# Four graph layers in one kernel: logit and maximum steps alternate in layer 1, squares are summed on ScalarE and steps are interleaved in layer 3

## The chip, the core and the metric

The kernel runs on one core of a Trainium2 chip. A core has five engines with a queue each: TensorE (PE in the profile), VectorE (DVE), ScalarE (ACT), GpSimd (POOL) and SyncE (SP, which here only starts DMAs). Each engine takes its instructions in the order in which they are written, and an instruction can wait for a semaphore that another engine counts up. The metric is the device time of one execution in microseconds, the median of three runs.

## The reference

Four graph layers work on 12,500 nodes of 64 features and 212,500 edges, each behind a layer norm and a ReLU, with the result added to `x`. Layers 1 and 3 are attention layers: a logit for each edge, a softmax over the edges that end in one node, and the weighted sum of rows. In the numbering of the change, layer 1 is the first block and layer 3 the third one.

```python
# layer 1 (h = relu(layernorm(x)); bias added at the end)
x_l, x_r = h @ W_l, h @ W_r
e = leaky_relu(x_l[src] + x_r[dst], 0.2) @ att
p = exp(e - segment_max(e, dst)[dst])
out = segment_sum(p / segment_sum(p, dst)[dst] * x_l[src], dst) + bias
# layer 2: y = segment_sum(w * h[dst], src)
# layer 3: x = [h[src], h[dst], edge_attr]
q = x @ Wq + bq
t = layer_norm(relu(x @ W0 + b0), g0, beta0)
t = layer_norm(relu(t @ W1 + b1), g1, beta1)
logits = relu(t @ Wf + bf)               # then the same softmax and sum, with rows q
# layer 4: x @ W_self.T + b_self + segment_sum(w * h[src], dst) @ W_neigh.T + b_neigh
```

## The kernel before

The kernel first sorts the edges by their end node (about 2.9 ms, VectorE). Sorted edges are cut into 1760 steps of up to 128 edges, all of one block of 128 nodes. Four steps are a group, so each edge stage handles 440 groups.

**One group in layer 1** (`softmax_edges`). SyncE loads its edge records (`win`), GpSimd gathers the rows of the sending nodes (`rows`). VectorE makes from the node numbers a mask `neg`, 0 where edge and node belong together and a huge negative number elsewhere (`lo` at L714, masks at L729). TensorE turns it (`turn_one_hots`, L651), ScalarE copies the result into `hotT` (L617). TensorE expands the receiving nodes' rows (`add_rows`, L672), VectorE works out the logits in four instructions (`logits`, L739 to L747). ScalarE adds the logits to the masks (`mask_logits`, L609), TensorE turns that (`turn_logits`, L658), VectorE takes the maxima (L752), carries them from step to step with a scan (L757) and takes two differences (L760, L762). TensorE hands the maxima to the edges (`peaks_of_edges`, L680), which are negated into `nme` (L767, on VectorE). ScalarE takes the exponentials of the logits (`exp_logits`, L629) and of the corrections (`exp_peaks`, `cc`, L622). TensorE sums the weighted rows (`sums`, L644), and VectorE adds them to the running sums `acc` (L726).

**What sets the order.** A helper, `pipelined` (and `mlp_pipelined` for layer 3), writes each engine's queue from a list of pairs, a lag and a step. In turn t an engine does, in the order of the list, the step with lag 4 for group t-4, the one with lag 0 for group t, and so on. Nothing else decides the order: an engine whose next instruction waits does nothing else. Turns of different engines are tied by semaphores alone. `after(engine, semaphore, value)` is such a wait; where it says `g.c + 1` it asks for this group's result, with `g.c` for that of the group before, with `g.c - 1` for that two groups back. Most results have one buffer in PSUM or two in SBUF, so many waits ask that an older group has been read. Three of them matter here. `sums` of group g waits until VectorE has added up group g-1 (`sum_link`). The scan of group g waits for `cc` of group g-2. `turn_logits` of g waits for the maxima of g-1.

**Layer 3** (`mlp_nodes` for the nodes themselves, 25 groups, and `mlp_edges` for the edges, 440 groups) has the same softmax behind a two-stage network. There VectorE adds the gathered rows (`add_gathered`, L1335 and L1336), TensorE turns and multiplies (`mlp_turn0`, `mlp_first`), ScalarE squares (L1050), VectorE sums the squares (L1056), makes variances (L1080), GpSimd takes a power as a first guess of the inverse root (L1087), VectorE refines it in three instructions (`newton`, L1095 to L1097) and scales (`mlp_t`, L1105). A second such stage follows (`mlp_turn1`, `mlp_second`, squares at L1147, sums at L1062, `mlp_logit`). The variances of both stages, of groups three apart, are made together. The maxima (L1341), the scan (L1346), the negated maxima (L1356) and the sums (L1364) are as in layer 1; `add_rows` is at L1260 and L1262, `peaks_of_edges` at L1282, `sums` at L1292, the exponentials at L1225.

## Time and profile before

| what | us |
|---|---|
| median of three runs | 16019.66 (16000.08 to 16032.69) |
| the profiled execution | 16004.08, its span 16002.1 |
| TensorE busy | 8515.2 (53%) |
| VectorE busy | 9891.0 (62%) |
| ScalarE busy | 4445.9 (28%) |
| GpSimd busy | 9255.8 (58%) |
| edges of layer 1 | about 2920 to 5630 |
| edges of layer 2 and their sums | about 5777 to 8830 |
| nodes of layer 3 | about 8884 to 9040 |
| edges of layer 3 | about 9046 to 13360 |
| edges of layer 4 | about 13500 to 15735 |

No engine is busy all the time, and the shares over the whole span mix stages with different limits. So the useful reading is by stage and, since each stage repeats the same turn 440 times, by turn: its length, what each engine does in it, and which idle time stands before which instruction. A timeline row gives the start, the time from the start to the end of the row (of several like instructions, where it says so), and in brackets the engine's idle time before it with what ended it. TensorE's clock is granted at one of two levels, 2.4 GHz (1.00 in the profile) and 1.2 GHz (0.50); a value between them is a mean over a stretch with both.

### The profile page before, as it was taken

The page shows a single profiled execution, that of the slowest core. Times are in us where ns is not written, and L with a number is a line of the kernel's source. Part 1 is how long each engine was busy: PE and PEld are TensorE (multiplying, and loading weights), DVE is VectorE, ACT ScalarE, POOL GpSimd, SP SyncE. Part 2 cuts the span into 40 slices and gives each one's busy share as a digit, 9 for nine tenths or more (in the row PEclk, how much of TensorE's full clock was granted, in tenths as well). Part 3 has the DMA queues.
Part 4 walks back from the last instruction along what each step waited for, and adds up shares of the span by engine and source line. Part 5 has one row for each costly group of instructions (what it writes and reads, how often), then busy time and mean ns, then how long its engine had stood idle before and what let it go on. Part 6 is the DMA issues. An engine that isn't in the chain of part 4 may idle for free. (4 is left out here: it accounts for less than half of the span.)

```text
span 16002.1 us, 296513 instructions
## 1 busy us (share of the span) xinstructions
PE 8515.2 (53%) x49436; PEld 7455.5 (47%) x49437; DVE 9891.0 (62%) x37607; ACT 4445.9 (28%) x17066; POOL 9255.8 (58%) x9200
## 2 busy tenths in 40 slices
PE   1000000577777734444477788888888883333334
PEld 1000000477777734444467566666666663333333
DVE  9999996577777743333356666666666665444441
ACT  1022221355555511111100344444444441000001
POOL 0177777666666647777700355555555553777771
PEclk9999999888888855555589888888888885555555
DMA  0000000111111311111133111111111112111112
GB/s 16 11 15 14 15 15 14 26 29 29 29 29 29 28 29 34 34 34 34 33 82 92 49 31 32 32 32 32 31 32 32 32 32 31 27 28 27 28 27 23
DMA packets 1531813, 492.02 MB, mean 31 GB/s; under 512 B 1300270, under 2 KB 1419878, under 8 KB 1531470
## 3 DMA queue, kind: packets, MB, share of 16 engines
q0 software_dynamic: 279040, 306.31, 9.3%
q1 hardware_dynamic: 1252430, 182.60, 7.6%
q14 instruction: 306, 2.51, 0.1%
q8 instruction: 37, 0.61, 0.0%
HBM read 393.00 MB, written 98.20 MB: 31 GB/s over the span
## 5 line engine op out<-in xcount | busy, mean ns | idle before, releaser
L548 POOL DMA_INDIRECT recd_dram<-rec,pos_st x1680 | 1701.2, 1013 | 1209.7 <-ACT pos_st L471 696.5
L595 POOL DMA_INDIRECT rows<-xl_dram,win x1760 | 1676.3, 952 | 989.3 <-DMA win<-recd_dram 513.1
L804 POOL DMA_INDIRECT recs_dram<-rows,place x1760 | 1729.6, 983 | 713.4 <-issue 511.7
L958 POOL DMA_INDIRECT rows<-h_dram,win x1760 | 1667.3, 947 | 729.2 <-issue 535.0
L1192 POOL DMA_INDIRECT rows<-a_dram,win x1760 | 1697.8, 965 | 492.1 <-issue 484.6
L651 PE MATMUL bank<-identb,shared 128*128 128x128 bf16 x1760 | 192.5, 240 | 3010.4 <-DVE shared L729 3007.6
L971 PE MATMUL bank<-rows,ph 128*128 128x64 f32 x3520 | 853.6, 424 | 1531.9 <-DMA rows<-h_dram,win 1531.9
L1087 POOL TENSOR_TENSOR guess<-var,half 128x8 f32<-128x8 f32 x471 | 782.7, 1662 | 1471.4 <-DVE var L1080 1471.3
L651 PEld LDWEIGHTS bank<-identb,shared 128*128 128x128 bf16 x1760 | 119.6, 105 | 3034.5 <-issue 3032.9
L971 PEld LDWEIGHTS bank<-rows,ph 128*128 128x128 f32 x3520 | 783.9, 328 | 1601.6 <-issue 1601.6
L987 DVE TENSOR_SCALAR ph<-iota,lo,win 128x128 f32<-128x128 f32 x1760 | 506.1, 350 | 885.0 <-PE bank L971 884.9
L380 DVE TENSOR_TENSOR_SCAN acc<-acc,shared 128x168 int32<-128x168 uint8 x1980 | 1012.0, 552 | 0.0
L852 DVE TENSOR_TENSOR lo<-win,b 128x4 f32<-128x4 f32 x440 | 72.3, 164 | 1499.6 <-DMA win<-recd_dram 1499.6
L629 ACT ACTIVATE ph<-eh,nme 128x128 f32<-128x128 f32 x1760 | 562.5, 390 | 1289.7 <-DVE nme L767 1289.7
L830 PE MATMUL bank<-identb,shared 128*128 128x128 bf16 x1760 | 257.6, 301 | 1224.7 <-DVE shared L856 1224.4
L843 PE MATMUL bank<-tab,shared 128*128 x3520 | 864.0, 427 | 46.5 <-DVE rows L865 41.6
L843 PEld LDWEIGHTS bank<-tab,shared 128*128 128x128 f32 x3520 | 783.8, 328 | 155.3 <-issue 155.1
L1262 PEld LDWEIGHTS bank<-tab,shared 128*128 128x128 f32 x3520 | 690.4, 275 | 300.4 <-issue 300.4
L465 ACT ACTIVATE rec<-attr_in 128x48 f32<-128x48 f32 x560 | 136.7, 244 | 2272.5 <-DMA recd_dram<-rec,pos_st 1756.1
L830 PEld LDWEIGHTS bank<-identb,shared 128*128 128x128 bf16 x1760 | 153.2, 127 | 1294.6 <-issue 1294.5
L1364 DVE SCALAR_TENSOR_TENSOR acc<-acc,cc,bank 128x65 f32 x1760 | 496.0, 282 | 388.9 <-issue 184.5
L898 PE MATMUL bank<-shared,ph 128*128 128x128 f32 x4160 | 618.2, 301 | 196.9 <-DVE acc L923 145.1
(257 smaller groups left out, 25397.5 us busy)
## 6 DMA issues: line engine op xcount, KB each, us to landing
win<-recd_dram SPq DMA_DIRECT2D x5280, 10.5 KB, 1.7
shared<-recs_dram SPq DMA_DIRECT2D x520, 134.0 KB, 2.1
rows<-xl_dram,win POOLq DMA_INDIRECT x1760
recs_dram<-rows,place POOLq DMA_INDIRECT x1760
rows<-a_dram,win POOLq DMA_INDIRECT x1760
win<-recs_dram SPq DMA_DIRECT2D x1760, 1.5 KB
rows<-h_dram,win POOLq DMA_INDIRECT x1760
recd_dram<-rec,pos_st POOLq DMA_INDIRECT x1680
```

Source lines behind the costliest of these rows:

```text
L380: v.tensor_tensor_scan(o.run, o.same[:, 0:cc], o.same[:, 0:cc], o.base[:, ds(b, 1)], ALU.add, ALU.bypass).then_inc(s.rank_link[key], 1)
L548: pool.indirect_dma_start(k.recd_dram, bass.IndirectOffsetOnAxis(ap=k.pos_st[:, half, c:c + 1].bitcast(U32), axis=0), k.rec[:, half, c, :] ...
L595: pool.indirect_dma_start(k.rows[:, g.at, i, columns], None, k.xl_dram, bass.IndirectOffsetOnAxis(ap=k.win[:, g.at, i, 0:1].bitcast(U32), ...
L629: last = a.activation(k.ph[:, g.two, i, :], k.eh[:, g.at % 4, i, :], ACT.Exp, bias=k.nme[:, g.two, i:i + 1])
L804: pool.indirect_dma_start(k.recs_dram, bass.IndirectOffsetOnAxis(ap=k.place[:, g.at, i:i + 1].bitcast(U32), axis=0), k.rows[:, g.at, i, 0: ...
L843: last = pe.matmul(z_p(g.two)[:, i, :], k.hotT[:, g.at, i, :], k.tab[:, ds(b, 1), 0:D].rearrange("p a d -> p (a d)"), start=True, stop=True)
L898: last = pe.matmul(k.bank[g.at][:, 0:P], k.ph[:, g.two, i, :], k.seg[:, g.at, i * RECS:i * RECS + P], start=i == 0, stop=i == SEG - 1)
L958: pool.indirect_dma_start(k.rows[:, g.at, i, 0:D], None, table, bass.IndirectOffsetOnAxis(ap=k.win[:, g.at, i, 0:1].bitcast(U32), axis=0)) ...
L971: last = pe.matmul(sum_p(g)[:, i, :], weighted[:, g.two, i, :], k.rows[:, g.at, i, 0:D], start=True, stop=True)
L1087: pool.tensor_tensor(k.guess[:], k.var[:], k.half[:], ALU.pow).then_inc(s.guess_done, 1)
L1192: pool.indirect_dma_start(k.rows[:, g.at, i, 0:2 * D], None, k.a2_dram, bass.IndirectOffsetOnAxis(ap=k.win[:, g.at, i, 0:1].bitcast(U32), ...
L1262: last = pe.matmul(bank[0][:, i * 2 * D:(i + 1) * 2 * D], k.hotT[:, g.at, i, :], k.tab[:, ds(b, 1), :].rearrange("p a d -> p (a d)"), star ...
```

## The change

In layer 1 the negation of the maxima goes from VectorE to ScalarE. VectorE's `logits` (lag 2) and `peaks` (lag 4) become one step, `logits_and_peaks`, whose instructions alternate, and it stands ahead of `add_sums_and_one_hots` in the list. On TensorE `turn_one_hots` goes from the head of the list to its end, and on ScalarE `copy_one_hots` too, behind `mask_logits`. The lags and the waits inside the steps are those of before.

In layer 3 the sums of squares are no longer taken by VectorE: ScalarE squares each step's 64 columns apart, in four instructions in place of one, and each adds up its squares as it goes (`accum_out`). The negation goes to ScalarE here too. Masks alternate with the scan and the differences, additions to `acc` with the three refining instructions. The second stage's variances come one turn earlier (lag 5 in place of 6), and so do the logits' masks, the maxima, the exponentials and the sums. `me_p` moves to another PSUM bank, with two new waits (`sq_done`, and `nme_done` in `second`), and TensorE does `add_rows` ahead of `peaks_of_edges`.

```diff
-            pipelined(a, z, layer, [((6,), exp_peaks), ((5,), exp_logits), ((0,), copy_one_hots), ((2,), mask_logits)])
+            def minus_peaks_of_edges(g):
+                after(a, s.me_done, g.c + 1)
+                after(a, s.ph_done, g.c - 1)
+                a.activation(k.nme[:, g.two], me_p, ACT.Copy, scale=-1.0).then_inc(s.nme_done, 1)
+
+            pipelined(a, z, layer, [
+                ((5,), minus_peaks_of_edges), ((6,), exp_peaks), ((5,), exp_logits), ((2,), mask_logits),
+                ((0,), copy_one_hots)])
...
             pipelined(pe, z, layer, [
-                ((0,), turn_one_hots), ((6,), sums), ((1,), load_blocks), ((3,), turn_logits), ((1,), add_rows),
-                ((4,), peaks_of_edges)])
+                ((1,), load_blocks), ((6,), sums), ((3,), turn_logits), ((1,), add_rows), ((4,), peaks_of_edges),
+                ((0,), turn_one_hots)])
...
-            pipelined(v, z, layer, [
-                ((7,), load_blocks), ((7, 0), add_sums_and_one_hots), ((4,), peaks), ((5,), minus_peaks_of_edges),
-                ((2,), logits)])
+            def logits_and_peaks(new, old):
+
+                if old:
+                    after(v, s.ehT_done, old.c + 1)
+                    v.tensor_reduce(k.ms[:, old.two], mx_p, AX, ALU.max).then_inc(s.ms_done, 1)
+                    before, now = k.peak[:, ds(old.n * G, G)], k.peak[:, ds(old.n * G + 1, G)]
+                    fresh = k.fresh[:, ds(old.n * G, G)]
+                if new:
+                    after(v, s.gathered[new.at], loaded(new))
+                    after(v, s.z_done, new.c + 1)
+                    t = k.tmp.rearrange("p (g d) -> p g d", g=G)
+                    v.tensor_tensor(t, z_p(new.two)[:, :, 0:D], k.rows[:, new.at, :, columns], ALU.add).then_inc(s.z_added, 1)
+                if old:
+                    after(v, s.cc_done, old.c - 1)
+                    after(v, s.ms_done, old.c + 1)
+                    v.tensor_tensor_scan(now, fresh, k.ms[:, old.two], k.peak[:, ds(old.n * G, 1)], ALU.add, ALU.max
+                                         ).then_inc(s.now_done, 1)
+                if new:
+                    after(v, s.z_added, new.c + 1)
+                    v.scalar_tensor_tensor(k.lr, k.tmp, 0.2, k.tmp, ALU.mult, ALU.max).then_inc(s.lr_done, 1)
+                if old:
+                    after(v, s.now_done, old.c + 1)
+                    v.tensor_tensor(k.dp[:], before, fresh, ALU.add).then_inc(s.dp_done, 1)
+                if new:
+                    after(v, s.lr_done, new.c + 1)
+                    v.tensor_tensor(t, k.lr.rearrange("p (g d) -> p g d", g=G), rows_of(k.attw[:], G),
+                                    ALU.mult).then_inc(s.att_done, 1)
+                if old:
+                    after(v, s.dp_done, old.c + 1)
+                    v.tensor_tensor(k.dd[:, old.two], k.dp[:], now, ALU.subtract).then_inc(s.dd_done, 1)
+                if new:
+                    after(v, s.att_done, new.c + 1)
+                    v.tensor_reduce(k.e[:, new.at], t, AX, ALU.add).then_inc(s.e_done, 1)
+
+            pipelined(v, z, layer, [((2, 4), logits_and_peaks), ((7,), load_blocks), ((7, 0), add_sums_and_one_hots)])
...
-    after(a, s.ss_done[0], m)
-    hc = k.bank[5 + two].rearrange("p (g d) -> p g d", g=G)[:, :, D:2 * D]
-    a.activation(k.sq0[:], hc, ACT.Square).then_inc(s.sq_done[0], 1)
...
-def mlp_sums0(v, k, m):
-    s = k.s
-    after(v, s.sq_done[0], m + 1)
-    v.tensor_reduce(k.ss[:, 0], k.sq0[:], AX, ALU.add).then_inc(s.ss_done[0], 1)
...
+    after(a, s.var_done, dev.n0 + g.n - 1)
+    hc = k.bank[5 + g.two].rearrange("p (g d) -> p g d", g=G)[:, :, D:2 * D]
+    for i in range(G):
+        last = a.activation(k.sq0[:, i, :], hc[:, i, :], ACT.Square, accum_out=k.ss[:, g.two, 0, i:i + 1])
+    last.then_inc(s.sq_done[0], 1)
...
-    me_p = bank[3][:, 3 * P:3 * P + G]
-    dev = Deviations(k, first, first + 3)
+    me_p = bank[7][:, 3 * P:3 * P + G]
+    dev = Deviations(k, first, first + 2)
...
             mlp_pipelined(a, z, [
-                ((2,), lambda g: mlp_copy0(a, k, first + g.n)), ((5,), lambda g: mlp_square1(a, k, g.two, first + g.n)),
-                ((7,), mask_logits),
+                ((2,), lambda g: mlp_copy0(a, k, first + g.n)), ((5,), lambda g: mlp_square1(a, k, dev, g)),
+                ((6,), mask_logits), ((7,), minus_peaks_of_edges), ((7,), exp_logits),
                 ((4,), lambda g: mlp_copy1(a, k, first + g.n)),
-                ((0,), copy_one_hots), ((2,), lambda g: mlp_square0(a, k, g.two, first + g.n)), ((8,), exp_logits),
-                ((8,), exp_peaks)])
+                ((0,), copy_one_hots), ((2,), lambda g: mlp_square0(a, k, dev, g)), ((7,), exp_peaks)])
...
-                after(pe, s.nme_done, g.c, alone=True)
+                after(pe, s.sq_done[1], first + (min(g.n + 3, z.NG) if isinstance(g.n, int) else g.n + 3), alone=True)
...
+            def second(g):
+                after(pe, s.nme_done, g.c - 2, alone=True)
+                mlp_second(pe, k, first + g.n)
+
             mlp_pipelined(pe, z, [
-                ((1,), load_blocks), ((9,), sums), ((8,), peaks_of_edges), ((1,), add_rows),
-                ((4,), lambda g: mlp_turn1(pe, k, first + g.n, first + z.NG)),
-                ((0,), turn_one_hots), ((2,), lambda g: mlp_first(pe, k, g.two, first + g.n)), ((7,), turn_logits),
-                ((1,), turn_rows), ((4,), lambda g: mlp_second(pe, k, first + g.n))])
+                ((1,), load_blocks), ((8,), sums), ((1,), add_rows),
+                ((4,), lambda g: mlp_turn1(pe, k, first + g.n, first + z.NG)), ((7,), peaks_of_edges),
+                ((0,), turn_one_hots), ((6,), turn_logits), ((2,), lambda g: mlp_first(pe, k, g.two, first + g.n)),
+                ((1,), turn_rows), ((4,), second)])
...
+            def one_hots_and_peaks(new, old):
...
+                if old:
+                    after(v, s.ehT_done, old.c + 1)
+                    v.tensor_reduce(k.ms[:, old.two], mx_p, AX, ALU.max).then_inc(s.ms_done, 1)
...
+                for i in range(G):
+                    if new:
+                        mask = v.tensor_scalar(k.neg[:, new.at, i, :], k.iotab[:], k.lo[:, new.two, i:i + 1], NEG,
+                                               ALU.not_equal, ALU.mult)
+                    if old and i < 3:
+                        next(steps)
...
+            def sums_and_newton(old, g0, g1):
...
+                steps = dev.newton(v, g0, g1) if g0 or g1 else None
+                for i in range(G):
+                    if old:
+                        after(v, s.sum_link, old.c * G + i)
+                        v.scalar_tensor_tensor(nodes[i + 1], nodes[i], k.cc[:, old.two, i:i + 1], sum_p[:, i, :],
+                                               ALU.mult, ALU.add).then_inc(s.sum_link, 1)
+                    if steps and i < 3:
+                        next(steps)
...
             mlp_pipelined(v, z, [
-                ((0,), one_hots), ((3,), lambda g: mlp_sums0(v, k, first + g.n)),
-                ((6,), lambda g: mlp_sums1(v, k, g.two, first + g.n)), ((3, 6), lambda g0, g1: dev.variances(v, g0, g1)),
-                ((1,), add_gathered), ((8,), minus_peaks_of_edges), ((9,), load_blocks), ((9,), add_sums),
-                ((3, 6), lambda g0, g1: dev.newton(v, g0, g1)), ((3,), lambda g: mlp_t(v, k, g.two, first + g.n)),
-                ((6,), lambda g: mlp_logit(v, k, g.two, k.e[:, g.at], first + g.n)), ((7,), peaks)])
+                ((0, 7), one_hots_and_peaks), ((3, 5), lambda g0, g1: dev.variances(v, g0, g1)), ((8,), load_blocks),
+                ((1,), add_gathered), ((8, 3, 5), sums_and_newton), ((3,), lambda g: mlp_t(v, k, dev, g)),
+                ((5,), lambda g: mlp_logit(v, k, dev, g, k.e[:, g.at]))])
```

TensorE in layer 1, before: one turn's end and the next one's beginning (L680 peaks of edges, L651 turned masks, L644 sums, L658 turned logits, L672 expanded rows).

```order
L680 MATMUL bank<-peak,shared 128x1 x4
L651 MATMUL bank<-identb,shared 128x128 x4
L644 MATMUL bank<-rows,ph 128x128 x4
L86 TENSOR_LOAD steps
L658 MATMUL bank<-ident,eh 128x128 x4
L672 ISA
L672 MATMUL bank<-tab,shared 128x128
L672 ISA
```

TensorE in layer 1, after, one turn (L651 sums, L665 turned logits, L679 expanded rows, L687 peaks of edges, L658 turned masks).

```order
L651 MATMUL bank<-rows,ph 128x128 x4
L665 MATMUL bank<-ident,eh 128x128 x4
L679 ISA
L679 MATMUL bank<-tab,shared 128x128
L679 ISA
L679 MATMUL bank<-tab,shared 128x128
L679 ISA
L679 MATMUL bank<-tab,shared 128x128
L679 ISA
L679 MATMUL bank<-tab,shared 128x128
L687 MATMUL bank<-peak,shared 128x1 x4
L658 MATMUL bank<-identb,shared 128x128 x4
```

Before, the turned masks were the first thing behind the peaks and stood ahead of the sums; now a turn begins with the sums and ends with the turned masks.

ScalarE in layer 1, before (L617 copies the turned masks, L609 adds logits to masks, L622 `cc`, L629 exponentials).

```order
L622 ACTIVATE cc<-dd 128x4
L629 ACTIVATE ph<-eh,nme 128x128 x4
L617 ACTIVATE shared<-bank 128x512
L609 ACTIVATE eh<-shared,e 128x128 x4
L622 ACTIVATE cc<-dd 128x4
```

ScalarE in layer 1, after (L636 is the negation).

```order
L617 ACTIVATE shared<-bank 128x512
L636 ACTIVATE nme<-bank 128x4
L622 ACTIVATE cc<-dd 128x4
L629 ACTIVATE ph<-eh,nme 128x128 x4
L609 ACTIVATE eh<-shared,e 128x128 x4
L617 ACTIVATE shared<-bank 128x512
```

The copy of the turned masks now stands directly ahead of the negation and of `cc`; before, the four instructions of L609 stood between the copy and `cc`, and there was no negation.

TensorE in layer 3, before (L1292 sums, L1282 peaks of edges, L1260 and L1262 expanded rows).

```order
L86 TENSOR_LOAD steps
L1292 MATMUL bank<-rows,ph 128x65 x4
L1282 MATMUL bank<-peak,shared 128x1 x4
L1260 MATMUL bank<-wqe,atT 128x512
L1262 ISA
L1262 MATMUL bank<-tab,shared 128x128
```

TensorE in layer 3, after (L1296 sums, L1265 and L1267 expanded rows, L1114 `mlp_turn1`, L1287 peaks of edges).

```order
L1296 MATMUL bank<-rows,ph 128x65 x4
L1265 MATMUL bank<-wqe,atT 128x512
L1267 ISA
L1267 MATMUL bank<-tab,shared 128x128
L1267 ISA
L1267 MATMUL bank<-tab,shared 128x128
L1267 ISA
L1267 MATMUL bank<-tab,shared 128x128
L1267 ISA
L1267 MATMUL bank<-tab,shared 128x128
L1114 MATMUL bank<-ident,t 128x128 x2
L1287 MATMUL bank<-peak,shared 128x1 x4
```

The peaks of edges have moved behind the expanded rows and the first turning of the second stage.

## Rows read from the trace of the kernel before

**Rows 1.** Windows, one stage each: stretch, its length, busy us (instructions) per engine, TensorE clock.
```profile
2920.00:5630.00 2710.00, 2070.80 (x14080) 1962.22 (x14080) 2104.25 (x7924) 1374.28 (x4422) 1688.02 (x1773) 0.82 0.20 29
5777.00:8020.00 2243.00, 1109.62 (x5249) 931.85 (x5248) 711.68 (x3487) 395.77 (x1306) 1711.12 (x1742) 0.50 0.17 34
...
9046.00:13360.00 4314.00, 3493.94 (x20675) 2934.48 (x20673) 2629.78 (x11031) 2057.09 (x7039) 2431.17 (x2200) 0.84 0.16 32
```

**Rows 2.** One line each: count, min/median/max ns, first and last start in us.
```profile
L767 DVE TENSOR_SCALAR nme<-bank x440: 146/163/164, 2964.9 to 5622.7; 128x4 f32<-128x4 f32 x147
...
L1364 DVE SCALAR_TENSOR_TENSOR acc<-acc,cc,bank x1760: 280/282/286, 9105.8 to 13347.3; 128x65 f32 x196
```

**Rows 3.** Timeline, layer 1, at full clock: start us, us, engine, line, operation, [idle before, releaser].
```profile
4001.30 0.16 DVE L714 TENSOR_TENSOR lo<-win,b 128x4 f32<-128x4 f32 x1 [0.45 <-issue]
...
4003.02 0.28 DVE L726 SCALAR_TENSOR_TENSOR acc<-acc,cc,bank 128x65 f32 x1
...
4003.72 0.38 PE L651 MATMUL bank<-identb,shared 128*128 128x128 bf16 x4 [0.73 <-DVE shared L729]
...
4004.16 1.13 PE L644 MATMUL bank<-rows,ph 128*128 128x128 f32 x8
4004.40 0.23 DVE L757 TENSOR_TENSOR_SCAN peak<-fresh,peak,ms 128x4 f32 x1 [0.34 <-DVE ms L752]
...
4004.94 0.16 DVE L767 TENSOR_SCALAR nme<-bank 128x4 f32<-128x4 f32 x1
4005.05 0.42 DVE L739 TENSOR_TENSOR sq<-bank,rows 128x256 f32<-128x256 f32 x1
...
4005.57 0.63 PE L658 MATMUL bank<-ident,eh 128*128 128x128 f32 x4 [0.28 <-issue]
...
4006.32 0.57 ACT L617 ACTIVATE shared<-bank 128x512 f32<-128x512 bf16 x1
4006.43 0.42 DVE L747 TENSOR_REDUCE e<-sq 128x4 f32<-128x256 f32 x1
...
4006.93 0.95 PE L680 MATMUL bank<-peak,shared 128*128 x8
4007.31 0.16 DVE L714 TENSOR_TENSOR lo<-win,b 128x4 f32<-128x4 f32 x1 [0.46 <-issue]
...
4008.07 0.19 ACT L622 ACTIVATE cc<-dd 128x4 f32<-128x4 f32 x1
```

**Rows 4.** Timeline, layer 1, its first passes, at half clock.
```profile
2969.73 2.02 PE L644 MATMUL bank<-rows,ph 128*128 128x128 f32 x8
...
2971.55 1.06 PE L658 MATMUL bank<-ident,eh 128*128 128x128 f32 x4
...
2972.40 1.91 PE L672 MATMUL bank<-tab,shared 128*128 x8
...
2979.74 1.71 PE L680 MATMUL bank<-peak,shared 128*128 128x1 f32 x8
...
2981.53 0.59 PE L651 MATMUL bank<-identb,shared 128*128 128x128 bf16 x4
```

**Rows 5.** Waits of layer 3, 9200 to 13200 us: us in total, times, longest.
```profile
DVE hs L1335 <- PE bank L1262: 746.1, 370, 3.7
...
PE bank L1292 <- ACT ph L1225: 327.4, 349, 1.2
PE bank L1282 <- DVE peak L1346: 322.2, 316, 1.6
```

**Rows 6.** Groups by line, layer 3, same stretch: busy us, mean ns, idle before.
```profile
L1087 POOL TENSOR_TENSOR guess<-var,half 128x8 f32<-128x8 f32 x410 | 681.9, 1663 | 1280.4 <-DVE var L1080 1280.4
...
L1056 DVE TENSOR_REDUCE ss<-sq 128x4 f32<-128x256 f32 x409 | 168.5, 412 | 0.0
...
L1050 ACT ACTIVATE sq<-bank 128x256 f32<-128x256 f32 x410 | 157.1, 383 | 120.0 <-PE bank L1040 99.6
```

**Rows 7.** Timeline, layer 3: one pass's exponentials on ScalarE.
```profile
11000.78 1.26 ACT L1225 ACTIVATE ph<-eh,nme 128x128 f32<-128x128 f32 x4
```

173 lines of the change are left out of this document (72 added, 101 removed).

## The prediction

> **What bounds the kernel now.** I read the windows by stage first. In the edges of layer 1 VectorE is busy for 2104 of 2710 us, more than any other engine, and TensorE's granted clock is 0.82 in the mean; in the edges of layer 3 TensorE is busy for 3494 of 4314 us at 0.84, and nothing else comes near [rows 1]. The first and last starts of a line that runs once in a turn give the length of a turn: (5622.7 - 2964.9)/439 = 6.05 us in layer 1, and (13347.3 - 9105.8)/439 = 9.66 us in layer 3, from the line that runs four times a turn [rows 2]. Everything below is worked out for one turn and multiplied by 439. The timeline of one turn of layer 1 then shows VectorE without a real pause: what idles is 0.46 us ahead of `lo`, where block numbers are loaded, and 0.34 us between the maxima and the scan [rows 3]. TensorE has finished its turn by 4007.88 (L680 ends) and only waits for the next masks. So in layer 1 VectorE's own queue is the bound, and its waits for others are nothing. In layer 3 the waits tell: in 410 turns VectorE waits 746 us for the expanded rows, TensorE 322 us for the scan and 327 us for the exponentials [rows 5]. That is a ring: rows, VectorE's turn, scan, peaks of edges, rows again.
>
> **Layer 1, what is taken off VectorE.** The negation goes (0.11 us from start to start, 4004.94 to 4005.05), the 0.34 us before the scan are covered by the addition now between them (0.42 us), and some small gaps go: about 0.5 us in a turn of 6.05 [rows 3]. If all else stayed covered, that would be worth 439 x 0.5 = 220 us.
>
> **Layer 1, what is not covered any more.** The order was turned round without the lags. I follow the waits. In turn t VectorE ends with the additions to `acc` for group t-7 and the masks of t. TensorE's turn t begins with `sums` of t-6, which waits for just those additions (`sum_link`, one PSUM buffer). Only behind it come `turn_logits` of t-3, `add_rows` of t-1, `peaks_of_edges` and, last, `turn_one_hots` of t. ScalarE ends its turn t with `copy_one_hots` of t, which needs that; the negation and `cc` of group t-5 come behind the copy. And VectorE's turn t+1 now begins with the maxima of t-3, which need `turn_logits` of t-3, and goes on to the scan of t-3, which waits for `cc` of t-5. Before, VectorE had the additions and masks of the next turn to do while TensorE worked, so the maxima that it met next were a turn old. Now VectorE, TensorE and ScalarE stand in one ring, one behind the other, once a turn. The ring's length is the new turn:
>
> - From the last addition (ends 4003.30) to the start of `sums`: 0.42 us were seen to TensorE's next start, but with the last mask in it; I take 0.3.
> - TensorE: `sums` to `peaks_of_edges`, 4004.16 to 4006.93 = 2.77, less 0.28 for the gap ahead of L658, where the register load stood that now comes first; then 0.95 and 0.38 (L651). 3.82.
> - ScalarE's copy, 0.57 and 0.04 to begin. 0.61.
> - Negation and `cc`, two instructions on four columns, of which `cc` takes 0.19 and they overlap. 0.25.
> - To the scan, as seen after the maxima. 0.34.
> - Scan to the end of L747, 4004.40 to 4006.85 = 2.45, less 0.11 for the negation and 0.42 for L739, which comes before the scan. 1.92.
> - The gap ahead of `lo`. 0.46.
> - `lo` to the end of the last addition, 4001.30 to 4003.30. 2.00.
>
> The sum is 9.70 us at full clock [rows 3]. TensorE's part changes with its clock. At half clock the five blocks take 2.02, 1.06, 1.91, 1.71 and 0.59 us; the first three starts stand 1.82 and 0.85 apart, and the next two blocks overlap by about 0.2 and 0.15 as at full clock, so the part is 1.82 + 0.85 + 1.71 + 1.56 + 0.59 = 6.53 in place of 3.82 [rows 4]. The turn is then 12.41.
>
> Between 9.70 and 12.41 I must choose. At full clock TensorE would be busy for 3.8 of 9.7 us, 40%; at half clock for 6.5 of 12.4, 53%. The stage next to it, layer 2, has TensorE busy for 1110 of 2243 us, 49%, and never gets more than 0.50 [rows 1]. That speaks for the half clock. Against it, TensorE's work comes in one block of over 6 us with no pause in it, and the clock may rise within it. I take 11.7 and keep both ends. 439 x (11.7 - 6.05) = +2480 us; the ends are +1602 and +2792.
>
> The Trainium skill, TensorE: Matmul & The Clock Gate, section Part 1: The HAM clock gate, says that "the default state is throttled, and activity releases the throttle". By that rule a ring that leaves TensorE idle for over half of a turn would be at the half clock for most of it, +2792 and not +1602; this case's trace agrees, with 0.50 at 49% busy and 0.82 in layer 1 [rows 1].
>
> **Layer 3.** VectorE loses two sums of squares, 0.41 us each, and the negation; ScalarE gets the negation and eight squares of 64 columns for two of 256, 0.38 us each [rows 6]. An accumulating activation does not occur in this trace. One of 64 columns costs at least a quarter of the 0.38, 0.10, and its nearest row is a 128-column exponential, four of which take 1.26 us, 0.31 each [rows 7]; with the accumulator's unknown share I allow twice that, 0.63. I take 0.25, near the exponential, since the column count is half of it. ScalarE is busy for 2057/4314 x 9.66 = 4.6 us a turn; less 0.77, plus 0.19 and 8 x 0.25, it is 6.0, within 4.8 and 9.1. Only the upper end would reach the turn's length.
>
> The Trainium skill, ScalarE: Activation LUTs, section What ACT_TABLE_LOAD costs, gives an ACTIVATE with immediate scale and bias as 186 ns + 0.833 per column, neighbours overlapping by 93; by the page 64 columns are an estimated 239 ns, 146 apart, and ScalarE would stand at 5.2 us. The trace agrees for 256 columns, 383 ns against 399 [rows 6]; by it the squares hide, which lowers the chance of the second rival.
>
> The ring of layer 3 is opened. `add_rows` now stands ahead of `peaks_of_edges`, so VectorE's addition need no longer wait until the scan and the peaks are through. I looked for a ring as in layer 1: here the scan's group is served by logits turned a whole turn before, `cc` is two turns old at the scan, and the new wait of `peaks_of_edges` asks for squares that ScalarE does at the head of the same turn. None closes within a turn. What bounds it then is TensorE: 3494/4314 x 9.66 = 7.8 us busy a turn at the clock granted now [rows 1], and 6.6 if it were all at full clock (7.8 x 0.84). The idle part is 9.66 - 7.8 = 1.8 us, of which the three waits of rows 5 explain 1.6 on TensorE's side (649/410) and of the same ring. I leave 0.7 for gaps between steps and for waits that remain, since the block before `sums` still needs VectorE's last addition: 8.5 us. GpSimd's power, 1.66 us [rows 6], lies behind the variances and ahead of the refinement as before, and of VectorE's 5.9 us a turn (2630/4314 x 9.66) 4.9 are left, so even in a row these make 6.6, below 8.5. 439 x (8.5 - 9.66) = -509. The ends are 7.6, if the clock rises too (-904), and 9.66 (0). The 25 groups of the nodes, 156 us in all, change by a few us at most; I count nothing.
>
> **Sum.** 16004 + 2480 - 509 = 17975 for an execution like the profiled one, which was 16 us below the median: 17,990.
>
> **The rivals.** (1) *The same ring at full clock.* A block of TensorE work without a pause keeps the clock up, as in layer 1 today, 0.82 [rows 1]. Turn 9.70: 16020 + 1602 - 509 = 17,110. Against it stands layer 2 at 0.50. (2) *Layer 3 gains nothing or loses*, because eight accumulating squares on ScalarE cost 0.6 each and make it the bound (9.1 us, with its waits some 9.9): 16020 + 2480 + 105 = 18,600. For it: ScalarE's steps are now linked to each other through `sq_done` and `nme_done`. Against it: the 128-column row. (3) *Not slower.* The ring of layer 1 does not close, because the maxima and the scan that VectorE meets in a turn were served a turn earlier than I read from the lags. Then VectorE's 0.5 us count, and 16020 - 220 - 509 = 15,290. The point from which it decides is one turn of lag: if `turn_logits` and `cc` of the scan's group are done when VectorE ends its masks, nothing waits. The lists of steps say that they aren't.
>
> **How the numbers follow.** The forecast has a chance of 0.58, rival 1 0.20, rival 2 0.17, rival 3 0.05. The range takes in both ends of the clock in layer 1 with most of layer 3: from 16,850 (9.70, with layer 3 near 8) to 18,850 (12.4, with layer 3 near 9.7). Rival 3 is left out. A run of this kernel tells 0.2%, 32 us, from no change. Faster by more than that is rival 3 alone, 0.04 and 0.01 for a tie in which a half-closed ring eats just the gain; slower 0.95.
>
> **What would show it.** In layer 1: a turn of 9.7 to 12.4 us, with VectorE idle ahead of the maxima for about 2 us (released by TensorE's L665) and ahead of the scan for 2 us and more (released by ScalarE's `cc`); TensorE idle for over 4 us ahead of `sums`, released by VectorE's additions; a granted clock nearer 0.5 than 0.8. VectorE's idle share would rise to about half. In layer 3: a turn near 8.5, no wait of the expanded rows for the scan, accumulating squares of 0.2 to 0.3 us. I am wrong if layer 1's turn stays at 6 us, if the scan isn't released by ScalarE, or if ScalarE has no idle time in layer 3.

## The result and the profile after

| | before | changed |
|---|---|---|
| median, us | 16015.85 (16000.08 to 16032.69, four runs) | 17283.62 (17261.18 to 17304.58, four runs) |
| ratio | | 1.0791, interval 1.0772 to 1.081 |
| span of the profiled execution | 16002.1 | 17302.5 |
| turn of layer 1 | 6.04 | 10.15 |
| turn of layer 3 | 9.66 | 8.48 |
| turns of layers 2 and 4 | 5.11, 5.07 | 5.11, 5.08 |

The changed kernel is slower, by 1268 us where 1970 were forecast. The lengths of turns are read as before, from the first and last starts of a line. Of the changed kernel, `lo` of layer 1 (once a turn) and the additions of layer 3 (four times a turn), which answer to [rows 2]; columns: count, min/median/max ns, first and last start.

```profile
L721 DVE TENSOR_TENSOR lo<-win,b x440: 150/163/185, 2947.2 to 7404.3; 128x4 f32<-128x4 f32 x147
...
L1381 DVE SCALAR_TENSOR_TENSOR acc<-acc,cc,bank x1760: 269/281/287, 10917.9 to 14643.6; 128x65 f32 x196
```

(7404.3 - 2947.2)/439 = 10.15 us and (14643.6 - 10917.9)/439 = 8.49 us; the same reckoning on `lo` of layer 3 gives 8.48, which is used below. So layer 1 costs 439 x (10.15 - 6.04) = +1805 us and layer 3 gives 439 x 1.18 = 517 back: together +1288 of the 1300 us by which the span grew.

The windows of these two stages, in the changed kernel (stretch, length, busy us and instructions of PE, PEld, DVE, ACT, POOL, then TensorE's granted clock), answer to [rows 1]:

```profile
2920.00:7460.00 4540.00, 2207.43 (x14080) 2141.88 (x14080) 1982.29 (x7501) 1436.78 (x4869) 1689.31 (x1775) 0.67 0.11 17
10890.00:14690.00 3800.00, 3224.19 (x20592) 2618.16 (x20590) 2047.64 (x9750) 2493.51 (x13605) 2415.22 (x2182) 0.90 0.17 37
```

In layer 1 no engine is busy for half of the time any more: TensorE for 2207 of 4540 us, VectorE for 1982. The page's groups of the changed kernel say who waited for whom (busy us, mean ns, idle before and its releaser):

```profile
L651 PE MATMUL bank<-rows,ph 128*128 128x128 f32 x3520 | 900.2, 437 | 2288.7 <-DVE acc L733 2287.9
...
L617 ACT ACTIVATE shared<-bank 128x512 f32<-128x512 bf16 x440 | 262.8, 597 | 2819.2 <-PE bank L658 2819.2
L745 DVE TENSOR_REDUCE ms<-bank 128x4 f32<-128x512 f32 x440 | 304.2, 691 | 1317.2 <-PE bank L665 1317.2
```

The three waits are the ring: the sums wait for the additions, 5.2 us a turn; ScalarE's copy waits for the turned masks; VectorE's maxima wait for the turned logits, 3.0 us a turn. The timeline of one turn of layer 1 in the changed kernel shows the ring link by link; it answers to [rows 3].

```profile
4006.50 0.28 DVE L733 SCALAR_TENSOR_TENSOR acc<-acc,cc,bank 128x65 f32 x1
...
4007.04 2.05 PE L651 MATMUL bank<-rows,ph 128*128 128x128 f32 x8 [5.21 <-DVE acc L733]
4008.88 1.06 PE L665 MATMUL bank<-ident,eh 128*128 128x128 f32 x4
...
4009.73 1.27 PE L679 MATMUL bank<-tab,shared 128*128 x8
4009.97 0.69 DVE L745 TENSOR_REDUCE ms<-bank 128x4 f32<-128x512 f32 x1 [3.02 <-PE bank L665]
4010.84 0.95 PE L687 MATMUL bank<-peak,shared 128*128 x8
...
4011.65 0.38 PE L658 MATMUL bank<-identb,shared 128*128 128x128 bf16 x4
4012.07 0.60 ACT L617 ACTIVATE shared<-bank 128x512 f32<-128x512 bf16 x1 [6.40 <-PE bank L658]
...
4012.62 0.21 ACT L622 ACTIVATE cc<-dd 128x4 f32<-128x4 f32 x1
...
4013.01 0.23 DVE L756 TENSOR_TENSOR_SCAN peak<-fresh,peak,ms 128x4 f32 x1 [1.48 <-ACT cc L622]
...
4014.08 0.42 DVE L773 TENSOR_REDUCE e<-sq 128x4 f32<-128x256 f32 x1
...
4014.93 0.16 DVE L721 TENSOR_TENSOR lo<-win,b 128x4 f32<-128x4 f32 x1 [0.42 <-issue]
...
4016.64 0.28 DVE L733 SCALAR_TENSOR_TENSOR acc<-acc,cc,bank 128x65 f32 x1
```

The same turn in windows (columns as above) gives the clock of each part of TensorE's work:

```profile
4007.00:4010.00 3.00, 2.96 (x14) 2.99 (x15) 0.03 (x1) 0.00 (x0) 0.95 (x1) 0.50 0.11 22
4010.00:4012.10 2.10, 2.03 (x20) 1.86 (x19) 1.09 (x2) 0.03 (x1) 0.00 (x0) 0.96 0.14 15
```

From one last addition's end (4006.78) to the next one's (4016.92) it is 10.14 us, and along this ring each engine works while the next one waits for it. The sums at 2.05 and the turned logits at 1.06 are the half clock of [rows 4]; the peaks at 0.95 and the turned masks at 0.38 are the full clock of [rows 3]; the expanded rows at 1.27 lie between.

In layer 3 the waits of the changed kernel, 10900 to 14600 us (us in total, times, longest), answer to [rows 5]:

```profile
ACT nme L1238 <- PE bank L1287: 1115.1, 433, 5.1
DVE hs L1369 <- PE bank L1267: 1059.9, 432, 4.5
...
PE bank L1296 <- issue: 363.4, 415, 1.6
DVE var L1075 <- ACT sq L1146: 317.1, 388, 2.3
...
PE bank L1024 <- ACT hT L1124: 152.9, 408, 1.6
```

VectorE and ScalarE wait for TensorE, and TensorE is busy for 3224 of 3800 us [windows above]. What it has left idle in a turn is 0.88 us ahead of the sums, where nothing is waited for but the issue (363.4/415), and 0.37 ahead of L1024.

### The profile page after: what moved, and what is told of

Its sections match the earlier page's. It is cut to its first block and busy times, and to the rows that moved or that the text cites. A ratio compares the mean times of both kernels' runs of the same rounds, so it can differ in the third digit from the quotient of the medians.

```text
span 17302.5 us, 302278 instructions
## 1 busy us (share of the span) xinstructions
PE 8400.4 (49%) x49436; PEld 7330.2 (42%) x49437; DVE 9146.3 (53%) x35789; ACT 4975.4 (29%) x24456; POOL 9264.4 (54%) x9198
## 5 line engine op out<-in xcount | busy, mean ns | idle before, releaser
L651 PE MATMUL bank<-rows,ph 128*128 128x128 f32 x3520 | 900.2, 437 | 2288.7 <-DVE acc L733 2287.9
L651 PEld LDWEIGHTS bank<-rows,ph 128*128 128x128 f32 x3520 | 783.4, 327 | 2352.0 <-issue 2352.0
L975 PEld LDWEIGHTS bank<-rows,ph 128*128 128x128 f32 x3520 | 783.6, 328 | 1606.1 <-issue 1606.1
L658 PE MATMUL bank<-identb,shared 128*128 128x128 bf16 x1760 | 169.5, 218 | 2494.1 <-DVE shared L736 2493.3
L658 PEld LDWEIGHTS bank<-identb,shared 128*128 128x128 bf16 x1760 | 140.1, 117 | 2495.0 <-issue 2494.9
L617 ACT ACTIVATE shared<-bank 128x512 f32<-128x512 bf16 x440 | 262.8, 597 | 2819.2 <-PE bank L658 2819.2
L745 DVE TENSOR_REDUCE ms<-bank 128x4 f32<-128x512 f32 x440 | 304.2, 691 | 1317.2 <-PE bank L665 1317.2
L847 PEld LDWEIGHTS bank<-tab,shared 128*128 128x128 f32 x3520 | 783.7, 328 | 165.1 <-issue 164.9
L1369 DVE TENSOR_TENSOR hs<-bank,rows 128x256 f32<-128x256 f32 x440 | 186.6, 424 | 1080.5 <-PE bank L1267 1066.2
```

The costliest lines, as they stand in the source:

```text
L651: last = pe.matmul(sum_w[:, i, :], k.ph[:, g.two, i, :], k.rows[:, g.at, i, 1:2 * D + 1], start=True, stop=True)
L658: last = pe.transpose(negT_p[:, i, :], k.neg[:, g.at, i, :], k.identb[:])
L847: last = pe.matmul(z_p(g.two)[:, i, :], k.hotT[:, g.at, i, :], k.tab[:, ds(b, 1), 0:D].rearrange("p a d -> p (a d)"), start=True, stop=True)
L975: last = pe.matmul(sum_p(g)[:, i, :], weighted[:, g.two, i, :], k.rows[:, g.at, i, 0:D], start=True, stop=True)
```

## The experiments

All kernels ran beside the kernel before; each ratio is against its runs on the same chip. Turns are read from `lo` as above.

**l3_only.** The changed kernel, with `softmax_edges`, the function of layer 1, as it was before.

> The changed kernel with layer 1 as it was before, so layer 3's part of the change alone. Theory (two parts that add up): a turn of layer 3 of 8.50 us as in the changed kernel, one of layer 1 of 6.05, and 16016 - 510 = 15,510 us in all. Rival (the parts lean on each other, for instance through the clock or through what the stage before leaves): layer 3's turn differs from 8.50 by over 0.1 us, and the total is off 15,510 by over 50.

Measured: 15460.42 us, ratio 0.9657 (0.9641 to 0.9674); turns 6.04 and 8.45.

**l1_only.** The kernel before, with the changed `softmax_edges`.

> The kernel before with layer 1 of the changed one. Theory: a turn of layer 1 of 10.19 us, 16016 + 439 x 4.14 = 17,830 us. Rival (part of the loss comes from the new buffers or from layer 3): under 17,700.

Measured: 17794.14 us, ratio 1.1114 (1.1091 to 1.1136); turns 10.15 and 9.62. The two halves of the change add up to within 35 us: -550 and +1783 us make +1233, against 1268 measured for both. `l3_only` lies 50 us below what was expected, just inside the bound, and its turn of layer 3 is 8.45 where the changed kernel has 8.48.

**dve_list.** The changed kernel, with one list of VectorE in layer 1 turned back.

```diff
-            pipelined(v, z, layer, [((2, 4), logits_and_peaks), ((7,), load_blocks), ((7, 0), add_sums_and_one_hots)])
+            pipelined(v, z, layer, [((7,), load_blocks), ((7, 0), add_sums_and_one_hots), ((2, 4), logits_and_peaks)])
```

> The changed kernel with one line of VectorE's list in layer 1 in another order: load_blocks and add_sums_and_one_hots first, logits_and_peaks (still alternating) last. TensorE's and ScalarE's lists and the negation on ScalarE stay as changed. Theory (the loss is the ring that the order of VectorE's list closes): the maxima in turn t+1 then come behind the additions and masks of t+1, TensorE has nearly a whole VectorE turn (5.5 us) for its part, about 5.3 us to the scan at full clock, and the ring is slack: a turn of 5.5 to 5.7 us, 16016 - 510 - 200 = 15,300 us. If TensorE stays at half clock, its part of 8 us would decide, and the turn would be 6.5 to 8. Rival (the alternation itself, or the negation behind ScalarE's copy, costs the time): the turn stays above 9 us and the total above 16,800.

Measured: 15086.32 us, ratio 0.9421 (0.9405 to 0.9436); turn of layer 1 5.19, below the 5.5 to 5.7 expected. A row of its waits, 3000 to 5200 us, and its window of layer 1:

```profile
PE bank L651 <- DVE acc L733: 439.9, 302, 4.8
...
2920.00:5230.00 2310.00, 1808.33 (x13992) 1751.66 (x13993) 1872.23 (x7442) 1398.74 (x4827) 1691.58 (x1772) 0.86 0.24 34
```

The wait of the maxima for the turned logits, 3.0 us a turn, no longer occurs, TensorE's wait for the additions has gone from 5.2 to 1.0 us a turn (439.9 over some 424 turns), VectorE is busy for 1872 of 2310 us again. Not one instruction was added or removed, and 4.96 us a turn are gone. With the other lists as changed, the order of this one list is the whole loss. What is left of the change in layer 1 (the alternation, the negation on ScalarE, the lists of TensorE and ScalarE) brings 6.04 - 5.19 = 0.85 us a turn. Whether VectorE's order would close the ring with TensorE's and ScalarE's lists of before was not run.

**cc_early.** The changed kernel, with the corrections of layer 1 one turn earlier on ScalarE.

```diff
-                ((5,), minus_peaks_of_edges), ((6,), exp_peaks), ((5,), exp_logits), ((2,), mask_logits),
+                ((5,), minus_peaks_of_edges), ((5,), exp_peaks), ((5,), exp_logits), ((2,), mask_logits),
```

> The changed kernel with exp_peaks at lag 5 in place of 6 on ScalarE in layer 1, so that cc of a group is made one turn earlier and no longer stands behind the copy of the masks that the same VectorE turn just made. Theory (two rings, the longer over ScalarE and cc, the shorter over TensorE's turned logits and expanded rows): the scan's wait of 1.5 us goes, the waits of 3.0 and 0.45 us ahead of the maxima and of the addition stay, the turn is 8.7 us and the total 17284 - 650 = 16,630. Rival (one ring; the wait ahead of the scan only moves): the turn stays at 10.2 us, or falls by less than 0.5.

Measured: 16770.93 us, ratio 1.0475 (1.0454 to 1.0495); turn 9.03. TensorE in layer 1 of this kernel (timeline, as above), and two rows of its waits, 3000 to 5200 us:

```profile
4001.23 1.91 PE L679 MATMUL bank<-tab,shared 128*128 x8
4002.93 1.27 PE L687 MATMUL bank<-peak,shared 128*128 x8
...
4007.94 2.05 PE L651 MATMUL bank<-rows,ph 128*128 128x128 f32 x8 [3.50 <-DVE acc L733]
...
PE bank L651 <- DVE acc L733: 779.9, 241, 4.0
...
DVE sq L752 <- PE bank L679: 222.4, 242, 1.1
```

The link over ScalarE's copy to the scan is a real part of the ring. With it taken out, the scan waits for nothing any more and TensorE idles for 3.24 us a turn in the mean (779.9/241) in place of 5.2. But the rest of its turn is 9.03 - 3.24 = 5.79 us, where it was 10.15 - 5.2 = 4.95: in the turn above the expanded rows take 1.91 us and the peaks 1.27. The shorter ring came with a lower clock, 0.63 in place of 0.67 in the mean of the stage. VectorE's addition now waits 0.92 us a turn for the expanded rows (222.4/242) and not the 0.45 that was expected, and the turn is 0.3 us above the expected 8.7.

**fill.** The changed kernel, with four matmuls of 512 columns, whose result nobody reads, behind the turned masks of layer 1. This adds work.

```diff
+            def fill(g):
+                for i in range(4):
+                    pe.matmul(bank[7][:], k.ident[:], k.tab[:, 0:4, :].rearrange("p a d -> p (a d)"), start=True, stop=True)
...
-                ((0,), turn_one_hots)])
+                ((0,), turn_one_hots), ((0,), fill)])
```

> The changed kernel with four more matmuls (128x512, float32, of constant data, result never read) behind the turned masks on TensorE in each turn of layer 1; they add work that no result needs. At full clock they take about 3.4 us, and TensorE idles for 5.2 us there. Theory (the size of the ring hangs on the granted clock: 2.5 of its 5.0 us of TensorE work run at half clock): the clock stays at 1.00 through the turn, TensorE's part falls from 5.0 to about 3.8 us, the turn from 10.15 to 9.0, the total to 16,780. Rival (the clock falls by itself at the wait, whatever stands ahead, or the added work delays the sums): a turn of 10.2 us or more.

Measured: 16714.55 us, ratio 1.0426 (1.0405 to 1.0447); turn 8.89. TensorE in layer 1 of this kernel, and the window of its layer 1:

```profile
4002.24 1.13 PE L651 MATMUL bank<-rows,ph 128*128 128x128 f32 x8 [1.85 <-DVE acc L737]
...
4003.64 1.06 PE L679 MATMUL bank<-tab,shared 128*128 x8
...
4005.35 0.38 PE L658 MATMUL bank<-identb,shared 128*128 128x128 bf16 x4
4005.57 3.65 PE L693 MATMUL bank<-tab,ident 128*128 128x512 f32 x8
...
2920.00:6840.00 3920.00, 3168.23 (x17420) 2173.76 (x17420) 1961.74 (x7413) 1422.56 (x4811) 1671.22 (x1768) 0.97 0.14 20
```

The four matmuls take 3.65 us a turn and stand where TensorE idled. The clock is 0.97 in place of 0.67, the sums take 1.13 us and not 2.05, and the turn falls by 1.26 us. The ring is still closed, since the sums still wait for the additions, so the clock's part in the changed ring is about 1.3 us a turn. The full-clock ring of the prediction, 9.70, was itself 0.8 too long: TensorE's part of it, from the start of the sums to the end of the turned masks, is 3.49 us here, where 3.82 was taken.

**pe3_undone.** The changed kernel, with TensorE's order in layer 3 turned back.

```diff
-                ((1,), load_blocks), ((8,), sums), ((1,), add_rows),
-                ((4,), lambda g: mlp_turn1(pe, k, first + g.n, first + z.NG)), ((7,), peaks_of_edges),
+                ((1,), load_blocks), ((8,), sums), ((7,), peaks_of_edges), ((1,), add_rows),
+                ((4,), lambda g: mlp_turn1(pe, k, first + g.n, first + z.NG)),
```

> The changed kernel with peaks_of_edges put back ahead of add_rows in TensorE's list of layer 3, all else as changed. Theory (layer 3's gain is mainly the opened ring): VectorE's addition again waits for scan, peaks and rows; 0.95 of VectorE's last steps, 1.4 to the scan's end, 0.4, 1.0 of peaks, 1.9 to 3.4 of rows, 0.9 of the addition and 1.5 of sums and refinement make 8.1 us at full and 9.6 at half clock, and I expect a turn of 9.2, 300 us more than the changed kernel: 17,590. Rival (the gain is VectorE's lighter load and TensorE is the bound in either order): the turn stays within 0.15 of 8.48.

Measured: 17310.75 us, ratio 1.0798 (1.078 to 1.0816); turn of layer 3 8.50. The theory falls: the order to which the prediction gave the gain is worth nothing in the changed kernel. Three rows of TensorE's waits, 10900 to 12500 us, show that the wait is there:

```profile
PE bank L1287 <- DVE peak L1353: 110.3, 119, 3.7
...
PE bank L1296 <- issue: 70.3, 117, 1.3
PE bank L1287 <- ACT sq L1146: 59.0, 69, 1.0
```

In these 188 turns TensorE waits 0.90 us a turn ahead of the peaks of edges, but only 0.37 ahead of the sums, where the changed kernel has 0.88, and the 0.37 ahead of L1024 is gone. The idle time has moved, and its sum is nearly the same.

**pe3_alone.** The same edit alone, in the kernel before.

```diff
-                ((1,), load_blocks), ((9,), sums), ((8,), peaks_of_edges), ((1,), add_rows),
-                ((4,), lambda g: mlp_turn1(pe, k, first + g.n, first + z.NG)),
+                ((1,), load_blocks), ((9,), sums), ((1,), add_rows),
+                ((4,), lambda g: mlp_turn1(pe, k, first + g.n, first + z.NG)), ((8,), peaks_of_edges),
```

> The kernel before with one edit: in TensorE's list of layer 3 add_rows and the second stage's turning go ahead of peaks_of_edges. Theory (the opened ring alone gives most): a turn of 8.9 us in place of 9.66, total 15,680. Rival (VectorE's lighter load is needed): the turn stays above 9.4 and the total above 15,900.

Measured: 15272.54 us, ratio 0.9527 (0.9511 to 0.9543); turn of layer 3 7.97. Its window of layer 3:

```profile
9050.00:12500.00 3450.00, 2933.12 (x20162) 2506.36 (x20162) 2546.17 (x10709) 2033.15 (x6849) 2389.84 (x2161) 0.94 0.19 39
```

One line moved in the kernel before gives 1.69 us a turn, where 0.76 was expected, and more than all edits of layer 3 together (1.18). The ring that the prediction saw there was real. TensorE's busy time falls from 7.82 [rows 1] to 6.78 us a turn (2933/3450 x 7.97) and its idle time from 1.84 to 1.19. The matmuls are the same, so the 1.0 us of busy time is the clock, 0.94 in place of 0.84. The changed kernel has 7.20 and 1.28: most of what it gets less is busy time at a lower clock, 0.90. Why its clock is the lower one stands open.

**squares_dve.** The changed kernel, with the sums of squares of both network stages back on VectorE: one square of 256 columns on ScalarE each, and a `tensor_reduce` on VectorE ahead of the variances.

> The changed kernel with the sums of squares back on VectorE in both stages of layer 3 (one activation of 256 columns, one reduction of 0.41 us each), the order of all else as changed. Theory (VectorE idles 2.4 us a turn ahead of the gathered addition, behind the variances, so 0.8 us more of work there hides; ScalarE saves about 1.0 us): the turn of layer 3 stays within 0.15 us of 8.48, the total within 65 us of 17,284. Rival (VectorE's lighter load is where the gain came from): the turn is 9.1 or more, the total above 17,550.

Measured: 17307.96 us, ratio 1.0798 (1.078 to 1.0816); turn of layer 3 8.42. Moving the sums to ScalarE is worth nothing in the changed kernel. Its squares there (groups of ScalarE in layer 3: busy us, mean ns, idle before; then two neighbours from the timeline):

```profile
L1146 ACT ACTIVATE sq<-bank 128x64 f32<-128x64 f32 x1734 | 367.0, 248 | 0.0
L1146 ACT ACTIVATION_READ_ACCUMULATOR sq<-bank 128x1 f32 x1733 | 361.0, 235 | 0.0
L1056 ACT ACTIVATE sq<-bank 128x64 f32<-128x64 f32 x1736 | 353.8, 217 | 16.0 <-PE bank L1044 16.0
L1056 ACT ACTIVATION_READ_ACCUMULATOR sq<-bank 128x1 f32 x1736 | 347.6, 205 | 0.0
...
12701.54 0.21 ACT L1056 ACTIVATE sq<-bank 128x64 f32<-128x64 f32 x1
...
12701.74 0.21 ACT L1056 ACTIVATE sq<-bank 128x64 f32<-128x64 f32 x1
```

**load_behind.** The changed kernel, with TensorE's load of block numbers in layer 3 behind the sums.

```diff
-                ((1,), load_blocks), ((8,), sums), ((1,), add_rows),
+                ((8,), sums), ((1,), load_blocks), ((1,), add_rows),
```

> The changed kernel, with one edit in layer 3: TensorE's load of block numbers, which stands at the head of its turn with 0.82 us of idle TensorE behind it, moves behind the sums, so that it runs under them. Theory: in the changed layer 3 TensorE's own queue is the bound, with this gap in it, and the gap also lets the clock fall in every second turn or so. The turn goes from 8.48 to 7.9 us or less (0.5 of the gap and some clock), the granted clock of the stage to 0.93 or more: 17,284 - 250 = 17,030 us or less. Rival: what sets the turn is the chain over ScalarE's squares, the variances and the refinement on VectorE; then the idle time only moves to another place, turn 8.4 to 8.6, 17,250 to 17,340 us.

Measured: 16752.64 us, ratio 1.0452 (1.0431 to 1.0473); turn of layer 3 7.24. The gap, in TensorE's timeline of the changed kernel:

```profile
12710.90 0.68 PE L1133 MATMUL bank<-w2c,hT 128*128 128x130 f32 x4
12712.44 1.08 PE L1296 MATMUL bank<-rows,ph 128*128 128x65 f32 x8 [0.85 <-issue]
```

The same place in `load_behind`, and its window of layer 3:

```profile
12006.03 1.00 PE L1296 MATMUL bank<-rows,ph 128*128 128x65 f32 x8
12007.25 1.10 PE L1265 MATMUL bank<-wqe,atT 84*128 84x512 f32 x2 [0.22 <-issue]
...
10890.00:14000.00 3110.00, 2824.00 (x20075) 2308.77 (x20076) 1976.78 (x9397) 2420.39 (x13247) 2372.27 (x2142) 0.99 0.21 43
```

The gap of 0.85 has become one of 0.22 behind the sums, and the clock has gone from 0.90 to 0.99. The turn is 1.24 us shorter, twice the 0.63 that the gap gives: the other half is busy time, 7.20 to 6.57 us a turn, and that is the clock. In the changed kernel it was low at the expanded rows in a good third of the turns: about 160 of the 440 took over 1.5 us for L1265, and such a turn is some 9.5 us long where the others take 7.8. Two starts of L1265, 9.45 us apart, the first at half clock:

```profile
12703.90 2.00 PE L1265 MATMUL bank<-wqe,atT 84*128 84x512 f32 x2
...
12713.35 1.08 PE L1265 MATMUL bank<-wqe,atT 84*128 84x512 f32 x2
```

**load_undone.** `load_behind`, with the peaks of edges ahead of the expanded rows again.

```diff
-                ((8,), sums), ((1,), load_blocks), ((1,), add_rows),
-                ((4,), lambda g: mlp_turn1(pe, k, first + g.n, first + z.NG)), ((7,), peaks_of_edges),
+                ((8,), sums), ((1,), load_blocks), ((7,), peaks_of_edges), ((1,), add_rows),
+                ((4,), lambda g: mlp_turn1(pe, k, first + g.n, first + z.NG)),
```

> The changed kernel with the load behind the sums in layer 3, and there the peaks of edges put back ahead of the expanded rows on TensorE. With the load at the head this swap was worth nothing (turn 8.50 for 8.48). Theory: the ring over the scan was only hidden by TensorE's gap; now that the turn is 7.24 us it shows: the expanded rows wait for the scan, and the turn is 7.7 to 8.2 us, the whole 16,950 to 17,170 us. Rival: earlier lags and the scan at the head of VectorE's turn have made that order harmless at any turn length: 7.1 to 7.4 us, 16,750 within 60.

Measured: 17292.48 us, ratio 1.0789 (1.0767 to 1.081); turn of layer 3 8.46. Its waits in layer 3, and a row of TensorE's timeline there:

```profile
PE bank L1287 <- DVE peak L1353: 401.4, 269, 4.9
...
PE bank L1287 <- ACT sq L1146: 163.5, 154, 3.4
...
12013.17 1.05 PE L1287 MATMUL bank<-peak,shared 128*128 x8 [0.96 <-DVE peak L1353]
```

The theory's direction holds, and its size was too small (7.7 to 8.2 expected). With the old order TensorE waits 1.3 us a turn for the scan or the squares ((401.4 + 163.5)/426), 0.96 us in the turn above, at nearly the place where it otherwise waits for the load. So in the changed layer 3 each of the two edits is worth nothing without the other (8.50, 8.48, 8.46 us with at most one of them) and both together 1.2 us, half of it the clock. That is what `pe3_undone` had hidden.

**best.** `pe3_alone`, with layer 1 as in `dve_list`.

> Layer 1 of the changed kernel with VectorE's list turned back (turn 5.19 us seen, 6.04 before) together with the layer 3 of before with the one order edit on TensorE (turn 7.97 us seen, 9.66 before). Theory: the two parts are independent, as they were in the runs that undid one part: 16,016 - 0.85 x 439 - 1.69 x 439 = 14,900 us, within 50. Rival: the stages hand something on (a clock, late loads), then over 14,950.

Measured: 14900.44 us, ratio 0.9298 (0.9283 to 0.9314); turns 5.19 and 7.96.

**both_lists.** The changed kernel with the edits of `dve_list` and `load_behind`.

> The changed kernel with two lists reordered: in layer 1 VectorE's (additions and masks first again), in layer 3 TensorE's load of block numbers behind the sums. Theory: the gains of the two runs that did one each add up, 15,086 - (17,284 - 16,753) = 14,555 us, turns 5.19 and 7.24 us. Rival: with both in place the stages disturb each other, over 14,620.

Measured: 14571.85 us, ratio 0.9093 (0.9078 to 0.9108); turns 5.22 and 7.23, where 5.19 and 7.24 were expected. This beats both kernels: 9% faster than the kernel before, from the same instructions as the changed one, with two lists in another order.

## Why the prediction was right and wrong

**What bounded layer 1 before, and the ring.** Right. The ring was named with its links and its order, and each link is in the timeline after. Of what was to show it, the maxima wait 3.0 us for L665 (about 2 forecast), the sums 5.2 us for the additions (over 4), and VectorE is idle for over half of the stage. The scan waits for `cc`, but for 1.5 us, where 2 and more were forecast, and the clock, 0.67, is nearer to 0.8 than to 0.5, where it was to be nearer 0.5. `dve_list` shows that with all other lists as changed the order of VectorE's list decides: turned back, it opens the ring.

**The gain on VectorE.** Mis-sized: 0.5 us a turn was forecast if all stayed covered, 0.85 was measured. Left out were the 0.43 us that the two differences save by starting under the wide steps (the scan's stretch in the table below); with the 0.11 and the 0.34 of the prediction they make 0.88. That gives rival 3 no support, since it had the ring not close.

**The length of the ring.** This is the term that was mis-sized: 11.7 us taken, 10.15 measured, 675 of the 706 us by which the forecast lies above the result. Link by link, as forecast at full clock and as measured in the turn above:

| link | forecast | measured |
|---|---|---|
| last addition to `sums` | 0.30 | 0.26 |
| TensorE's part | 3.82, at half clock 6.53 | 4.99 |
| copy, negation, `cc` | 0.86 | 0.80 |
| to the scan | 0.34 | 0.18 |
| scan to the end of `e` | 1.92 | 1.49 |
| gap ahead of `lo` | 0.46 | 0.43 |
| `lo` to the last addition | 2.00 | 1.99 |

Of the 1.55 us that are too many, 0.83 are TensorE's part (11.7 leaves 5.82 for it, 4.99 was measured) and 0.72 the others. The largest of these is the scan's stretch. It was taken from before with its two differences in a row, while in the changed order they start under the wide steps; `e` ends 0.43 us earlier. The wait from `cc` to the scan gave 0.16 more. TensorE's part was also added up at full clock without the 0.15 us by which the turned masks start under the peaks (3.82, where `fill` shows 3.49), and it was chosen near the half clock, on the strength of layer 2, 0.50 at 49% busy [rows 1]. The changed layer 1 has TensorE just as busy, 2207 of 4540 us, 49%, and gets 0.67. The mean share of busy time did not decide between the two. TensorE's work in the changed layer 1 comes in one block of 5 us after 5 us of nothing: the clock is 0.50 through the sums, the turned logits and part of the expanded rows, and 0.96 through the rest. "The clock may rise within it" stood in the prediction as the objection, and should have been taken as a case with a price of its own between the two ends.

The Trainium skill, TensorE: Matmul & The Clock Gate, section Part 1: The HAM clock gate, has activity release the throttle. The trace agrees, within each turn and in `fill`, where added work brought 0.97 and a shorter turn. The +2792 us that the prediction put beside it, with all of TensorE's work at the half clock, did not come: about 3 of its 5 us ran at it.

**Layer 3, the sum.** -509 forecast, -517 measured; the ends 7.6 and 9.66 held it. That it came so near is in part luck. The bound was named rightly, TensorE, and the expanded rows no longer wait for the scan. Its parts were off in opposite directions: 7.8 us busy and 0.7 idle forecast, 3224/3800 x 8.48 = 7.20 busy and 1.28 idle measured, the clock 0.90 where 0.84 was kept. So of the 1.18 us a turn, 0.62 is a faster clock, to which the forecast gave nothing, and 0.56 is idle time, to which it gave 1.1.

**Layer 3, the reason.** Half wrong. The prediction gave the gain to the order of `add_rows` and `peaks_of_edges`. In the kernel before that edit alone is worth 1.69 us a turn. In the changed kernel it is worth nothing, as long as the load of block numbers stands at the head of TensorE's turn (`pe3_undone`), and 1.2 us once it doesn't (`load_undone` against `load_behind`). The prediction looked for the next bound among engines and rings and booked the rest as "gaps between steps"; it did not look for what is issued in these gaps. Before, the load at the same place cost nothing visible, since the sums waited for the exponentials there, 0.8 us a turn [rows 5]. Which of the other edits (lags, alternation, negation) brought the turn of `pe3_undone` to 8.50 from 9.66 was not separated. The sums of squares are worth nothing in the changed kernel, but they were only tried with the load at the head, which hid the order too.

**The squares.** 0.25 us forecast, four in 0.80 us measured, 0.20 each; ScalarE is busy for 2494/3800 x 8.48 = 5.6 us a turn (6.0 forecast). Rival 2 had them at 0.6 and falls. The Trainium skill, ScalarE: Activation LUTs, section What ACT_TABLE_LOAD costs, gives by its formula an estimated 239 ns for 64 columns, 146 apart; the trace agrees with the duration (217 and 248 ns), not with the distance, 0.20 us, and a read of the accumulator stands between each two of them.

**The rivals.** Rival 1, 17,110, came nearer than the forecast, but by luck: the clock was not at full, which cost about 1.3 us a turn, and its ring of 9.70 was 0.8 too long, and the two errors cancel in part. Nothing speaks for rival 3: the ring closed.

## What to carry to other kernels

When a list of pipelined steps is reordered, write out for each engine what its first step of a turn waits for: if that is made in the same turn, by an engine that itself waited for this one's last step, the turn becomes the sum of all engines' parts, whatever was saved. Two stalls close together in one queue can hide each other, so that an edit that undoes one of them measures as nothing until the other is gone, as in layer 3 here; test such edits in pairs. When a bound engine shows idle time released by its own issue, look for the register load behind it and move the load behind a step that runs long enough.

## What the runs showed of the hardware

The load of TensorE's block numbers takes 1.0 us on its queue (in the changed kernel; count, min/median/max ns, first and last start):

```profile
L86 PEldq TENSOR_LOAD <-steps x1320: 996/1002/1190, 2948.3 to 14598.8; - x189
```

Matmuls issued ahead of it go on under it, and those behind it wait, 0.85 us at the head of layer 3's turn and 0.22 behind the sums.

The mean share of busy time did not decide TensorE's clock. At 49% busy it was 0.50 in layer 2 and 0.67 in the changed layer 1. Taking 0.6 us of idle time out of each turn of layer 3 moved it from 0.90 to 0.99, and 3.65 us of useless matmuls in layer 1 from 0.67 to 0.97 and made the kernel 3.3% faster (16714.55 against 17283.62 us). Why the clock of the changed layer 3 falls in some turns and not in others, and why it is 0.94 in `pe3_alone`, was not settled.

An activation that sums its output leaves a second record, the read of the accumulator, of 205 to 235 ns, which lies beside the next activation: four squares of 64 columns start 0.20 us apart, and cost 0.80 us in place of 0.38 for one of 256 columns [rows 6].
